# Moving the second section's input norms into the head, and the last section's gate silu five positions earlier

## The edit

The positions of the second section's norms go from 0 to 8 of the first section to 9 to 13 of the head (a position of -64 is the head's first). Its `hm` is kept in two tiles of `y` that the second section's sums use later; `ln2a` of that section no longer waits for the residual of the first, and the copy into `y` waits until the second residual is added. The second input lies in `yg_s` in both kernels, loaded in the head. The last section's `silu_g` moves from position 33 to 28.

```diff
-FIRST_POS = dict(PRE_POS, ln1=0, ln1b=1, ln1_rs=3, ln2a=4, ln2b=5, ln2s=6, ln2sb=7, ln2_rs=8, hn=9, hnb=10, hxm=11,
-                 hx=13)
+FIRST_POS = dict(PRE_POS, ln1=-55, ln1b=-55, ln1_rs=-54, ln2a=-53, ln2b=-53, ln2s=-52, ln2sb=-52, ln2_rs=-51, hn=9, hnb=10,
+                 hxm=11, hx=13)
+LAST_POS = dict(PRE_POS, silu_g=64 + 28)
...
-                    table = (HEAD_POS, FIRST_POS)[k] if k < 2 else PRE_POS
+                    table = (HEAD_POS, FIRST_POS)[k] if k < 2 else LAST_POS if k == NSEC - 1 else PRE_POS
...
+        def hm_of(k):
+
+            return y[:, 1, 0:2, :].rearrange("p a c -> p (a c)").rearrange("p (j d) -> p j d", j=JT) if k == 1 else hm[:, :, :]
...
-                    gp.tensor_tensor(hm[:, :, :], hm[:, :, :],
+                    gp.tensor_tensor(hm_of(k), hm_of(k),
...
-                    gp.tensor_tensor(x_of(k), x_of(k), hm[:, :, :], ALU.add).then_inc(s_hx, 1)
+                    gp.tensor_tensor(x_of(k), x_of(k), hm_of(k), ALU.add).then_inc(s_hx, 1)
...
-                        last = nc.scalar.activation(hn[:, j, :], hm[:, j, :], ACT.Identity, scale=rs_p[:, 1, j:j + 1],
+                        last = nc.scalar.activation(hn[:, j, :], hm_of(k)[:, j, :], ACT.Identity, scale=rs_p[:, 1, j:j + 1],
...
+                    if k == 1:
+                        act.wait_ge(s_hx, 2)
                     nc.scalar.copy(y[:, k % 2, a, :], bank_of(k, b)[:, :]).then_inc(s_ppf, 1)
...
-                    wait(dve, s_hx, k)
+                    wait(dve, s_hx, k if k > 1 else 0)
...
-                    stats(hm, st_p, mv_p, s_pch, 3 * k + 3, s_pst, step == "ln2sb")
+                    stats(hm_of(k), st_p, mv_p, s_pch, 3 * k + 3, s_pst, step == "ln2sb")
```

More of the change, by code:

```diff
@@ L986, in pre @@
                         dve.wait_ge(s_prow, 16 * (k // 2 + 1))
-                    wait(dve, s_hx, k)
+                    wait(dve, s_hx, k if k > 1 else 0)
                     for j in range(JT):
-                        last = nc.vector.scalar_tensor_tensor(hm[:, j, :], x_of(k)[:, j, :], mv_p[:, j, 0:1],
+                        last = nc.vector.scalar_tensor_tensor(hm_of(k)[:, j, :], x_of(k)[:, j, :], mv_p[:, j, 0:1],
                                                               pre_row[:, 0:D], ALU.subtract, ALU.mult)
@@ L994, in pre @@
                     for j in range(JT):
-                        last = nc.vector.scalar_tensor_tensor(hm[:, j, :], hm[:, j, :], rs_p[:, 1, j:j + 1],
+                        last = nc.vector.scalar_tensor_tensor(hm_of(k)[:, j, :], hm_of(k)[:, j, :], rs_p[:, 1, j:j + 1],
                                                               pre_row[:, D:2 * D], ALU.mult, ALU.add)
```

## The program it belongs to

```python
mod = (_silu(c) @ wmod).reshape(4, 6, 1, -1)      # sa, ca, ga, sb, cb, gb
h = _layernorm(x) * (1 + ca) + sa                 # x: 4 x 1024 x 256
# _L0_attn_ref(h): a selective-scan block
h2 = _layer_norm(h, norm_w, norm_b)
xs, res = split(h2 @ in_proj_w)                   # 512 + 512
xs = silu(causal_depthwise_conv(xs, conv_w, conv_b))
dr, Bm, Cm = split(xs @ x_proj_w)                 # 128, 16, 16
delta = softplus(dr @ dt_proj_w + dt_proj_b)
y = selective_scan(xs, delta, -exp(A_log), Bm, Cm, D_param)   # 16 states
y = (y * silu(res)) @ out_proj_w + h
x = x + ga * y
# then layernorm, modulation, one expert of 8 chosen per batch, and
x = x + gb * ffn(layernorm(x) * (1 + cb) + sb)
```

## Where the time went without the edit

| | us |
|---|---|
| median of three runs | 1186.96 |
| profiled execution, its own time | 1193.61 |
| its span | 1191.8 |
| VectorE busy | 1016.5 (85%) |
| TensorE busy (matmuls) | 938.1 (79%) |
| GpSimd busy | 925.0 (78%) |
| ScalarE busy | 719.2 (60%) |
| first section's norms in the head, 16.32 to 21.78: `ln2a`, `ln2b`, statistics, their aggregation | 1.76, 1.82, 1.40, 0.38 |
| first scan starts at | 65.73 |
| one scan, mean | 1.21 (no carry), 1.27 (with carry) |
| a table load of ScalarE beside the last gate's silu | 1.28 (one ahead, one behind) |

### One profiled run, no edit

The page is one execution under the profiler, slowest core; times in us unless marked ns, Lnnn a source line. Parts: engine busy times, 40 slices in busy tenths (PEclk is TensorE's granted clock), DMA queues, the critical chain, the costliest instruction groups (busy, mean ns, idle before and its releaser), DMA issues.

```text
span 1191.8 us, 13992 instructions
## 1 busy us (share of the span) xinstructions
PE 938.1 (79%) x4280; PEld 633.2 (53%) x4280; DVE 1016.5 (85%) x1306; ACT 719.2 (60%) x1161; POOL 925.0 (78%) x578
## 2 busy tenths in 40 slices
PE   4957677788669787978889786978888887657778
PEld 1335335544455466645665465636665466545666
DVE  2578979999899999999989989999989799879710
ACT  1435667457646677468666776568666866457342
POOL 5078889997998799878988799878988798669200
PEclk9977878797879898989899898989899899779889
DMA  5022301211115312320134202321133212311011
GB/s 149 16 71 73 100 24 45 96 64 45 45 58 162 101 54 71 124 71 24 54 125 145 82 32 78 117 71 39 58 114 106 82 58 88 131 55 33 4 45 36
DMA packets 64827, 87.79 MB, mean 74 GB/s; under 512 B 15722, under 2 KB 52590, under 8 KB 63726
## 3 DMA queue, kind: packets, MB, share of 16 engines
q1 hardware_dynamic: 61570, 86.89, 22.9%
q10 hardware_dynamic: 3184, 0.02, 0.2%
HBM read 70.80 MB, written 16.09 MB: 73 GB/s over the span
## 4 chain that ended last, share of the span: by engine, by line
PE 39%; DVE 19%; issue 18%; ACT 12%; POOL 10%; DMA 1%; ACTq 1%; DVEq 0%; POOLq 0%; SPq 0%
DVE h L937 8%; DVE y L947 7%; PE pH L1155 7%; PE pp L1259 5%; POOL h L559 5%; PE pp L1228 4%; PE pq L1325 3%; PE pq L1367 3%; PE pq L1312 2%; ACT pA L673 2%; PE pY L1163 2%; PE pp L1241 2%; PE pA L1312 1%; POOL z L568 1%; ACT L666 1%
## 5 line engine op out<-in xcount | busy, mean ns | idle before, releaser
L559 POOL TENSOR_TENSOR h<-du,b_bc 128x1024 f32<-128x1024 f32 x256 | 604.2, 2370 | 97.6 <-PE pH L1155 49.4
L673 ACT ACTIVATE pA<-delta,A_c 128x512 f32<-128x512 f32 x512 | 350.8, 692 | 223.1 <-DVE h L937 222.1
L1155 PE MATMUL pH<-ident,h 128*128 128x128 f32 x1536 | 262.1, 300 | 128.9 <-DVE y L947 88.1
L937 DVE TENSOR_TENSOR_SCAN h<-pA,carry,h 128x512 f32<-128x512 f32 x256 | 321.8, 1273 | 12.8 <-ACT pA L673 12.6
L937 DVE TENSOR_TENSOR_SCAN h<-pA,h 128x512 f32<-128x512 f32 x256 | 307.2, 1213 | 26.5 <-ACT pA L673 24.0
L1155 PEld LDWEIGHTS pH<-ident,h 128*128 128x128 f32 x1536 | 195.9, 153 | 220.8 <-DVE y L947 121.2
L947 DVE SCALAR_TENSOR_TENSOR y<-pH,C_t,y 128x512 f32<-128x512 f32 x384 | 281.1, 732 | 36.8 <-PE pH L1155 36.2
L568 POOL TENSOR_TENSOR z<-h,c_bc 128x512 f32<-128x512 f32 x128 | 163.4, 1276 | 48.7 <-DVE h L937 48.7
L1228 PE MATMUL pp<-hnT,w_in 128*128 128x512 f32 x248 | 124.7, 614 | 7.1 <-ACT y L808 3.6
L1241 PE MATMUL pp<-xpre,diag_w 128*128 128x512 f32 x224 | 108.5, 594 | 0.0
L1163 PEld LDWEIGHTS pY<-ident,z 128*128 128x128 f32 x512 | 69.7, 154 | 41.7 <-issue 29.4
(11 more groups left out here) (210 smaller groups left out, 1205.2 us busy)
## 6 DMA issues: line engine op xcount, KB each, us to landing
b_bc<-brow_d SPq DMA_DIRECT2D x64, 512.0 KB, 3.7
c_bc<-crow_d SPq DMA_DIRECT2D x64, 128.0 KB, 4.1
yg_d<-yg_s SPq DMA_DIRECT2D x7, 1024.0 KB, 4.9
yg_c<-yg_d SPq DMA_DIRECT2D x12, 512.0 KB, 5.7
w<-in_L_ffn_W SPq DMA_DIRECT2D x8, 512.0 KB, 4.0
x_t<-in_L_attn_x SPq DMA_DIRECT2D x7, 512.0 KB, 4.4
hx_d<-x_t SPq DMA_DIRECT2D x7, 512.0 KB, 2.9
hx_c<-hx_d SPq DMA_DIRECT2D x12, 256.0 KB, 5.6
```

Source lines behind the costliest of these rows:

```text
L559: gp.tensor_tensor(h[:, i % HB, two, :], du[:, S % 2, two, :], b_bc[:, i // 2 % 2, i % 2:i % 2 + 1, :].to_broadcast((P, 2, TL)), ALU.mult) ...
L673: nc.scalar.activation(exp_place(i, dt), delta[:, S % 2, dt, :], ACT.Exp, scale=A_c[:, dt, n:n + 1]).then_inc(s_dA, 1)
L937: nc.vector.tensor_tensor_scan(h[:, i % HB, dt, :], exp_place(i, dt), h[:, i % HB, dt, :], first, ALU.mult, ALU.add).then_inc(s_scan, 1)
L1155: last = nc.tensor.transpose(pH[(NV * j + lt) % 2][:, dt * P:(dt + 1) * P], h[:, j % HB, dt, lt * P:(lt + 1) * P], ident[:, :])
```

## A guess before measuring

GpSimd was taken to pace the first section's start, with VectorE waiting on it. The terms summed as 1187 - 12 (norms) - 2 (silu) = 1173 us, 8 times in 10 between 1166 and 1181.

## On the chip

New time over old: 0.9872, so faster.

The changed kernel takes 1172.29 us (median of four runs, 1170.86 to 1172.57), beside 1186.35 us for the kernel before (1183.93 to 1189.75): so 14.1 us less by the medians; the ratio of the runs is 0.9872, interval 0.9844 to 0.9900. In the timed runs the kernel before lies between 1180 and 1190 us, so medians of the experiments are uncertain by some us, and the traces are compared by a mark as well.

The account below looks back on a forecast made before the run.

Parts of the forecast that it names:

- GpSimd paces the start of the section, and about 12 us of its time come free: Start of first scan section: GpSimd sets the pace; removing 9.39 us idle and six small operations gains 11 to 12 us.
- VectorE's norm work was taken to be covered by GpSimd's time, and the whole 9.39 us to be a wait for the statistics: First section's start: GpSimd idles 9.39 us for statistics; afterwards VectorE has some 7 us of work per four scans or less.
- slower case: Late head work slowed by GpSimd, first scan some 10 us later, silu stall adding 4 us: near 1193 us; slower 0.03.
- The head pays little: Head: convolution starts near 37.1 us, 4.1 us late; modulation ends near 51.1 us, inside the 4.54 us gap.
- The silu is worth 2 us: Last section: silu and table loads hold ScalarE 4.5 us; at position 28 they delay one exp about 2.4 us.

## Review

### Why the prediction was right, and where a step of it was off

The time was forecast as 1173 us and is 1172.29 us. The main cause of the 14.1 us is that GpSimd no longer stands still at the start of the first section: from the first scan to position 33 of that section, where ScalarE starts the gate silu, the kernel before takes 76.35 us, the changed one 64.41, which is 11.9 us, with GpSimd busy for 47.83 in place of 38.46 us between 65 and 113 us. With the norms alone moved the kernel took 1175.06 us against 1187.35; with the silu alone moved 1181.27 against the same.

**GpSimd paces the start of the section, and about 12 us of its time come free.** Right, in size and in engine: the sum took 9.39 us of idle time and six small operations. Three runs show the engine. With 7.2 us more of products on GpSimd the kernel took 1179.85 us, 7.6 us more, and reached position 33 5.8 us later. With VectorE's statistics, and ten further ones in place of its two-tensor operations, put back at the old positions without a wait, it took 1171.26 us (the kernel before took 1183.27 beside it) and reached position 33 within 0.2 us of the changed kernel. With the two waits between VectorE and GpSimd added to that, and the six small GpSimd operations with them, GpSimd idled 4.72 us, position 33 came 6.0 us later, and the kernel took 1182.03 us. That median is 10.8 us higher; the part beyond the 6.0 us has no explanation here.

**VectorE's norm work was taken to be covered by GpSimd's time, and the whole 9.39 us to be a wait for the statistics.** This step was incomplete. The same norm operations put back without any wait made position 33 come 7.5 us later (the kernel took 1175.56 us), and the trace shows `scalar_tensor_tensor` with two tensors in SBUF held up beside GpSimd's products: such an operation took up to 2.57 us instead of 0.47 us, VectorE fell behind, and GpSimd stood 3.92 us for its scans. In the kernel before, the four centring operations took 6.83 us beside the same products; the prediction read that row, but named the slowing only in its slower case. So GpSimd's idle time before had two causes, and position 33 gives their prices. With the waits and the small operations but no slowed VectorE operation it came 70.68 us after the first scan, with neither 64.65 us: the waits and small operations are worth 6.0 us. The kernel before, with the slowed operations besides, needs 76.35 us: they are worth about 5.7 us more, about what they were stretched by (6.83 - 1.67 = 5.2 us). Without them GpSimd's idle time was 4.72 and not 9.39 us. The 7.5 us of the run above is more, since all eight operations ran beside products there and took 12.9 us in place of 3.8. In the head the same four operations took 1.67 us beside an idle GpSimd, so the move took both causes away.

These two views, by the instruction's line, show it (ns shortest/median/longest, then first and last start in us): the kernel before, in the section, then the changed kernel, in the head.

```profile
L989 DVE SCALAR_TENSOR_TENSOR hm<-yg_s,mv_p,pre_row x4: 472/2016/2558, 78.5 to 84.8; 128x256 f32<-128x256 f32 x4
```

```profile
L996 DVE SCALAR_TENSOR_TENSOR y<-yg_s,mv_p,pre_row x4: 476/477/484, 31.4 to 32.6; 128x256 f32<-128x256 f32 x4
```

The Trainium skill, "SBUF — State Buffer", section "Who interferes with whom", says that a VectorE instruction with two SBUF inputs contends with a GpSimd instruction that reads SBUF, and one with at most one such input outside the two-port modes does not. The traces agree with both halves: 0.47 us became up to 2.57 us, and five `bn_stats` took 1.71 us beside the products, where four took 1.41 us in the head.

**The head pays little.** Right: the convolution was put at 37.1 us and began at 36.58; the operation behind the modulation, which was to stay where it was, began at 51.19 us after a wait of 0.60 us, against 51.57 before. Only 0.6 us of room is left there. The first scan came 0.72 us earlier, at 65.01 us, which says nothing: other runs with the same head have it from 63.83 to 64.94 us.

**The silu is worth 2 us.** Mis-sized: it is worth 3.6 us. The distance between two residual additions around it was 28.60 us with the silu at position 33 and 24.99 us at 28 (25.02 in the changed kernel). The gain of 4.5 us behind position 33 was right (6.72 to 2.10 us); the cost at position 28 was put at 2.4 us and was 0.71. In the one profile that the prediction had, late copies (ScalarE waited 2.03 us for them) had held the exps back near there; in both runs with the silu at 28 ScalarE had its exps done about when VectorE began the scan ahead, and the residual addition and its statistics filled most of the silu's time. The two terms as measured, 11.9 + 3.6 = 15.5 us, are 1.4 us more than the medians show, which is within the spread of the kernel before. So that the forecast met the median within 0.7 us is in part luck: its silu term was 1.6 us short, and the medians are not known that closely.

**The slower case** (a late head, the silu's stall larger) did not come: neither the convolution nor the modulation met a busy GpSimd, whose program in the head was over but for four small operations. Beside the convolution these took 2.73 us, where the same four took 1.64 us earlier in the head, and the convolution's own operations were as fast as before (2.33 us for three).

What stays open: between the two profiles the lead grows from 12.7 us at the first gate silu to 15.8 us at the seventh, and ends at 21.0 us of span, where the medians differ by 14.1. The profiled execution of the kernel before took 1193.61 us, 6.65 us above the median of 1186.96, so the spans overstate the gain. With the silu alone moved the program is the old one up to the seventh gate silu, and that profile went from 0.9 us ahead of the kernel before at the first to 2.8 us at the seventh (923.07 against 925.86 us). So a growth of 1.9 us is found between two executions of the same code; the 3.1 us are not put down to the change, and where they come from is not shown.

### What to carry to other kernels

At the start of a pipe look for the engine that is full from then on, and count what its in-order program makes it wait for: a few small operations that need another engine's answer cost its idle time on top of their own (4.72 us beside 2.8 us here). Independent work of a known place, such as an input's norms, belongs where that engine has nothing to do. Before counting an operation as free because its engine has gaps, see whether its operands let it run beside the neighbour's: a row with several times its usual duration, as 6.83 us here for 1.67, can be a wait inside the instruction, and no idle time shows it.

### What the runs showed of the hardware

With the norms' operations put back on VectorE without waits, a two-tensor operation of 0.47 us took up to 2.57 us beside products of 2.35 us, about one product each, while those products grew only to 2.52 us: there VectorE paid nearly all. Scans, which read one operand from PSUM, stayed at 1.21 us in the same stretch.

Who pays is not fixed. At the end of the head VectorE's last two-tensor operation meets GpSimd's first product. In the changed kernel the product began 0.18 us earlier, and VectorE's operation took 3.26 us; in the kernel before both began at 62.20 us, VectorE's took its usual 1.23 us, and the product took 3.42 us in place of 2.36 (the row below has it with the next two). The changed kernel first, then the kernel before:

```profile
61.65 2.36 POOL L564 TENSOR_TENSOR h<-du,b_bc 128x1024 f32<-128x1024 f32 x1 [22.19 <-DMA b_bc<-brow_d]
61.83 3.26 DVE L1038 TENSOR_TENSOR du<-delta,xs 128x1024 f32<-128x1024 f32 x1
```

```profile
62.20 1.23 DVE L1031 TENSOR_TENSOR du<-delta,xs 128x1024 f32<-128x1024 f32 x1
62.20 8.04 POOL L559 TENSOR_TENSOR h<-du,b_bc 128x1024 f32<-128x1024 f32 x3 [31.77 <-DMA b_bc<-brow_d]
```

TensorE's granted clock fell in the stalled stretch. From 80 to 95 us, before and after (busy us of TensorE's matmuls, its weight loads, VectorE, ScalarE and GpSimd; PEclk is the granted clock, 1.00 being 2.4 GHz):

```profile
core 0: us, PE busy (x) PEld busy (x) DVE busy (x) ACT busy (x) POOL busy (x), PEclk, DMA share, GB/s
80.00:95.00 15.00, 5.64 (x24) 4.84 (x24) 14.96 (x24) 2.83 (x6) 5.61 (x6) 0.56 0.12 40
```

```profile
80.00:95.00 15.00, 9.34 (x50) 6.00 (x50) 14.09 (x16) 9.99 (x18) 15.00 (x8) 1.00 0.22 79
```

In the kernel before TensorE did no matmul from 80 to 85 us, where its granted clock fell, and from 85 to 105 us that clock was 0.50, its lower level of 1.2 GHz; in the changed kernel it was 1.00, the full 2.4 GHz, from 75 to 95 us and fell to 0.51 from 95 to 100 us, behind a stretch of 5 us with 1.80 us of matmuls. The clock did not set the pace here: the run that put one-tensor work back on VectorE has a granted clock of 0.82 from 65 to 113 us, where the changed kernel has 0.89, and both reached position 33 within 0.2 us of each other.
